# A decoder block on one core: attention scores computed twice, the second time with keys as weights, in place of transposed probabilities

## What was changed

The scores are computed as before, and the maxima are taken from them. Then the same products are computed a second time into the same banks, with the keys as weights and the queries streamed, so that (head, key) lies on the partitions and tokens along the columns (`turned_scores_of`); this is done in the step of the first scores, behind the second maximum and ahead of the transposition of the maxima. The negated maxima are added in 16 smaller matmuls, with the roles of the two operands exchanged (`less_maxima`), and the exponential writes `probT` itself. The four quarters of transposes, and the four copies, are gone. GpSimd's next keys (`kblk`) wait for the turned scores and not for the first ones. The shared expert's wait for both halves of the exponential (`prob_done`) stays.

```diff
 # GpSimd
                     if not first(n):
-                        pool.wait_ge(S["s_done"], n)
+                        pool.wait_ge(S["turned_done"], n)
                     pool.tensor_tensor(kblk[:] ...
 # ScalarE, probabilities(t, h)
                 if h == 0 and not first(t):
-                    act.wait_ge(S["tp_done"], 4 * t)
-                act.activation(prob[:, 1024 * h:1024 * h + 1024], scores[:, 1024 * h:1024 * h + 1024],
+                    act.wait_ge(S["av_done"], t)
+                if first(t):
+                    act.wait_ge(S["wosum_done"], 1)
+                act.activation(probT_flat[:, 1024 * h:1024 * h + 1024], scores[:, 1024 * h:1024 * h + 1024],
                                ACT.Exp, scale=XSCALE).then_inc(S["prob_done"], 1)
-            def quarter(t, q, bank):
-                act.wait_ge(S["tp_done"], 4 * t + q + 1)
-                act.activation(probT[:, 4 * q:4 * q + 4, :].rearrange("p c q -> p (c q)"), bank[:], ACT.Copy) \
-                    .then_inc(S["tpA_ev"], 1)
...
                     probabilities(c, 1)
-                    quarter(c, 1, B7)
...
-                if live(2):
-                    quarter(c, 3, B7)
 # VectorE
-            def quarter(t, q):
-                dve.wait_ge(S["tp_done"], 4 * t + q + 1)
-                dve.tensor_copy(probT[:, 4 * q:4 * q + 4, :].rearrange("p c q -> p (c q)"), B4[:]).then_inc(S["tpD_ev"], 1)
...
-                if live(2):
-                    quarter(c, 0)
...
-                if live(2):
-                    quarter(c, 2)
 # TensorE
-            def quarter(bank, q):
-                for j in range(4):
-                    cc = 4 * q + j
-                    last = pe.transpose(bank[:, j * P:j * P + P], prob[:, cc * P:cc * P + P], ident[:])
-                return last
+            def turned_scores_of():
+                for f in range(2):
+                    for j in range(2):
+                        for s_ in range(2):
+                            q = slice(SEQ * s_, SEQ * s_ + SEQ)
+                            for r_ in range(4):
+                                g = slice(32 * r_, 32 * r_ + 32)
+                                o = D * f + P * j + SEQ * s_
+                                last = pe.matmul(SB[r_][:, o:o + SEQ],
+                                                 kblk[g, f, s_, 2 * j:2 * j + 2, :].rearrange("p h k -> p (h k)"), qT[g, f, q],
+                                                 start=f == 0 and j == 0 and s_ == 0, stop=False, skip_group_check=True)
+                return last
+            def less_maxima(half):
+                for o in range(0, 512, P):
+                    for r_ in (2 * half, 2 * half + 1):
+                        g = slice(32 * r_, 32 * r_ + 32)
+                        last = pe.matmul(SB[r_][:, o:o + P], inj[g, o:o + P], mT[g, :], start=False, stop=True,
+                                         skip_group_check=True)
+                return last
...
 # TensorE, step: the four quarters at its start are gone, with their waits
-                    quarter(B4, 0).then_inc(S["tp_done"], 1)
...
-                    quarter(B7, 1).then_inc(S["tp_done"], 1)
...
-                    pe.wait_ge(S["tpD_ev"], 2 * c + 1)
-                    quarter(B4, 2).then_inc(S["tp_done"], 1)
-                    pe.wait_ge(S["tpA_ev"], 2 * c + 1)
-                    quarter(B7, 3).then_inc(S["tp_done"], 1)
...
                 if live(2):
-                    pe.wait_ge(S["tpD_ev"], 2 * c + 2)
+                    pe.wait_ge(S["prob_done"], 2 * c + 1)
                     pe.wait_ge(S["vblk_ev"], 2 * c + 2)
+                    if live(0):
+                        pe.wait_ge(S["v1_ev"], a + 1)
+                    else:
+                        pe.wait_ge(S["o2T_ev"], c)
                     av(0)
...
                 if live(2):
-                    pe.wait_ge(S["tpA_ev"], 2 * c + 2)
+                    pe.wait_ge(S["prob_done"], 2 * c + 2)
                     av(1).then_inc(S["av_done"], 1)
...
                 if live(1):
+                    pe.wait_ge(S["max_done"], 2 * b + 2)
+                    turned_scores_of().then_inc(S["turned_done"], 1)
                     pe.wait_ge(S["mlo_done"], b + 1)
...
                     next_qkv(a + 1)
                 if live(1):
                     pe.wait_ge(S["mT_ev"], b + 1)
-                    for r_ in range(4):
-                        g = slice(32 * r_, 32 * r_ + 32)
-                        last = pe.matmul(SB[r_], mT[g, :], inj[g, :], start=False, stop=True, skip_group_check=True)
-                        if r_ % 2:
-                            last.then_inc(S["inj_done"], 1)
+                    for half in range(2):
+                        less_maxima(half).then_inc(S["inj_done"], 1)
```

More of the change, by code:

```diff
@@ L226, in decoder_kernel @@
             "sil_done slot4_done slotE_done slotf_done slots_done supg_done supu_done sw_in t_step "
-            "tabTp_done tab_done table_step tcols_done tok_done tpA_ev tpD_ev tp_done up_done v1_ev vT1_ev "
+            "tabTp_done tab_done table_step tcols_done tok_done turned_done up_done v1_ev vT1_ev "
             "v_done vblk_ev vblk_set w1_in wo_in wosumD_step wosumP_step wosum_done wout_done wrec_done "
@@ L1109, in scores_of @@
                                              kblk[g, f, s_, :, :].rearrange("p h k -> p (h k)"),
-                                             start=f == 0, stop=False, skip_group_check=True)
+                                             start=f == 0, stop=f == 1, skip_group_check=True)
                 return last
@@ L1172, in step @@
                     last.then_inc(S["gate_done"], 1)
-                if live(2):
+                if drain(n, 2):
                     pe.wait_ge(S["prob_done"], 2 * c + 2)
-                    pe.wait_ge(S["tpD_ev"], 2 * c + 1)
-                    quarter(B4, 2).then_inc(S["tp_done"], 1)
-                    pe.wait_ge(S["tpA_ev"], 2 * c + 1)
-                    quarter(B7, 3).then_inc(S["tp_done"], 1)
-                if drain(n, 2):
                     shared_up(INLOOP)
@@ L1221, in step @@
                     pe.wait_ge(S["oT1_ev"], a + 1)
-                    if live(2):
-                        pe.wait_ge(S["tpA_ev"], 2 * c + 2)
-                    elif live(1):
+                    if live(1):
                         pe.wait_ge(S["ks_done"], a)
```

## The program it belongs to

```python
x = x + attn(layernorm(x))
x = x + xattn(layernorm(x), ctx, pos)
x = x + ffn(layernorm(x))             # 16 experts, 4 per token, and a shared expert

def xattn(x, ctx, pos):
    q = rope((x @ Wq).reshape(b, n, 32, 8), pos)
    k, v = split(ctx @ Wkv); k = rope(k, pos)
    logits = einsum('bqhd,bkhd->bhqk', q, k) / sqrt(8)
    w = softmax(logits, axis=-1)
    return einsum('bhqk,bkhd->bqhd', w, v).reshape(b, n, 256) @ Wout + bout
```

## Baseline

| | us |
|---|---|
| median of 3 runs (lowest, highest) | 686.22 (683.49, 686.51) |
| the profiled execution's own time | 685.13 |
| its span in the profile | 683.3 |
| TensorE matmul busy | 537.8 (79%) |
| VectorE busy | 373.3 (55%) |
| ScalarE busy | 277.8 (41%) |
| GpSimd busy | 278.4 (41%) |
| granted TensorE clock, mean | 0.925 |
| matmuls that transpose `prob`, busy (256 records) | 40.6 |

### Profiler output for the unedited kernel

How to read it: one execution, slowest core, us unless ns; L and a number is a source line. 1 busy time by engine, 2 the same in 40 slices (tenths; PEclk the granted TensorE clock), 3 DMA queues, 4 the chain that set the end, 5 groups by cost and what they waited for, 6 DMA issues and landing times.

```text
span 683.3 us, 16244 instructions
## 1 busy us (share of the span) xinstructions
PE 537.8 (79%) x5337; PEld 419.9 (61%) x5338; DVE 373.3 (55%) x1330; ACT 277.8 (41%) x741; POOL 278.4 (41%) x274
## 2 busy tenths in 40 slices
PE   2077778888889888898877774199999999999950
PEld 1056666777678776777656663067666666666730
DVE  5546887777877788777887342023233233223325
ACT  2444445565455655466433410033333333333310
POOL 1312224454335533355243240035555555555550
PEclk9579999999999999999989868599999999999975
DMA  9420222122221222122251012336656656666649
GB/s 275 165 82 13 60 63 91 38 92 85 69 68 62 92 77 76 59 70 94 68 188 46 34 49 76 111 69 104 104 95 98 107 97 98 101 103 96 103 67 348
DMA packets 63406, 64.72 MB, mean 95 GB/s; under 512 B 16240, under 2 KB 57456, under 8 KB 63216
## 3 DMA queue, kind: packets, MB, share of 16 engines
q1 hardware_dynamic: 48608, 43.55, 21.0%
q0 software_dynamic: 14448, 19.31, 17.1%
q10 hardware_dynamic: 288, 1.05, 0.5%
HBM read 35.65 MB, written 28.23 MB: 93 GB/s over the span
## 4 chain that ended last, share of the span: by engine, by line
PE 66%; DVE 11%; ACT 7%; issue 6%; SPq 5%; DMA 4%; POOL 0%; DVEq 0%; POOLq 0%
PE scores L1351 14%; PE scores L1360 13%; PE scores L1130 6%; PE bank L1208 5%; PE bank L1081 5%; PE bank L1093 5%; DVE mS L985 4%; PE bank L1075 3%; PE scores L1367 3%; PE bank L1140 2%; PE bank L1118 2%; ACT prob L536 2%; PE scores L1108 2%; PE scores L1140 1%; PE bank L1228 1%
## 5 line engine op out<-in xcount | busy, mean ns | idle before, releaser
L1351 PE MATMUL scores<-up_s,xn1T 128*128 x316 | 108.5, 467 | 0.6 <-ACT xn1T L649 0.6
L486 POOL DMA_INDIRECT acc<-cosT,sinT x40 | 62.4, 1559 | 86.3 <-DVE cosT L1043 78.5
L1360 PE MATMUL scores<-down_s,xn2T 88*128 x316 | 89.7, 407 | 1.6 <-DVE cosT L1043 1.5
L461 POOL DMA_INDIRECT routed<-xrow,sloti x64 | 63.1, 986 | 62.4 <-DVE sloti L821 47.8
L445 POOL TENSOR_TENSOR kT<-kr,ks 128x256 f32<-128x256 f32 x16 | 11.6, 724 | 172.0 <-DVE ks L992 172.0
L486 POOL DMA_INDIRECT acc<-cosT,probT x39 | 60.6, 1554 | 43.1 <-DVE cosT L1043 37.4
L1360 PEld LDWEIGHTS scores<-down_s,xn2T 88*128 88x128 f32 x316 | 54.0, 191 | 20.7 <-issue 14.6
L1351 PEld LDWEIGHTS scores<-up_s,xn1T 128*128 128x128 f32 x316 | 54.7, 193 | 18.2 <-issue 2.0
L1038 DVE TENSOR_TENSOR xn<-xn,scores 128x176 f32<-128x176 f32 x79 | 26.8, 339 | 63.1 <-ACT xn L653 63.1
L657 ACT ACTIVATE xn2T<-scores 88x256 f32<-88x256 f32 x79 | 30.0, 379 | 72.3 <-PE scores L1367 72.3
L1081 PE MATMUL bank<-ident,prob 128*128 128x128 f32 x256 | 40.6, 296 | 16.4 <-ACT prob L536 15.6
(11 more groups left out here) (199 smaller groups left out, 1164.7 us busy)
## 6 DMA issues: line engine op xcount, KB each, us to landing
up_s<-in_upw SPq DMA_DIRECT2D x16, 352.0 KB
sinT<-routed SPq DMA_DIRECT2D x40, 136.5 KB, 2.5
probT<-routed SPq DMA_DIRECT2D x39, 136.5 KB, 2.5
acc<-zeros SPq DMA_DIRECT2D x34, 128.0 KB
down_s<-in_downw SPq DMA_DIRECT2D x16, 176.0 KB
routed<-pad SPq DMA_DIRECT2D x17, 136.5 KB
ctxV<-in_ctxT SPq DMA_DIRECT2D x32, 64.0 KB, 2.1
xn3T_all<-acc SPq DMA_DIRECT2D x4, 512.0 KB, 5.7
```

The lines of the kernel that those rows point to most:

```text
L461: pool.indirect_dma_start(routed, bass.IndirectOffsetOnAxis(ap=sloti[:, k:k + 1], axis=0), xrow[:], None).then_inc(S["scattered"], 16)
L486: pool.indirect_dma_start(acc[k % 2], bass.IndirectOffsetOnAxis(ap=xg[k][:, D:D + 1].bitcast(I32), axis=0), y[k], None, compute_op=ALU.add ...
L1351: last = pe.matmul(SB[0][:, 0:2 * INTER], xgT[:, h * P:h * P + P], up_s[:, bass.ds(e, 1), h, :].rearrange("p a n -> p (a n)"), start=h == ...
L1360: last = pe.matmul(SB[1][:, 0:D], aT[:, h, :], down_s[:, bass.ds(e, 1), h, :].rearrange("p a n -> p (a n)"), start=h == 0, stop=h == 1)
```

## Timing with the edit

Slower: a run takes 0.91% more time than it did.

The change made the kernel slower: a median of 694.11 us over 20 runs (685.56 to 701.82), against 683.80 (681.76 to 689.71) for the kernel before beside it; the ratio is 1.0091, with a 95% interval of 1.0065 to 1.0117. The ratio goes by the fast runs and leaves out the six of the changed kernel that took 696.55 us and more, over 1.5% above its shortest, so it is smaller than the ratio of the two medians, 1.015. The forecast was 673 us. The runs of the changed kernel are spread twice as wide as those of the kernel before (16.3 us against 8.0), and the likely reason for that turns out to be the reason for the slowdown.

What follows compares the result with a forecast made beforehand. The prediction took a chain of waits alternating between TensorE and VectorE's maxima as the bound. Eleven steps 0.85 us shorter (9.3 us), plus 5 us for five others, less 1 us in the first, made 13 us: 673 us, range 664 to 684.

Steps and rivals of the forecast that it cites:

- from the end of the key and value products to the shared expert: Step with a shared expert: without the transposes it starts some 2.75 us after the products, not 4.44; 1.7 us saved.
- delay of the products by the turned product, net of a wait that was there: After the last maximum: 1.3 us of turned scores, of which TensorE would have waited 0.48 anyway; about 0.85 us added.
- That the transposes lay on the chain, and what taking them away saves: Between products and shared expert: exponential and sixteen transposes fill 4.44 us; removing the transposes saves 1.7 us a step.
- The price of the turned product: Turned scores on TensorE, ahead of the products: estimated at 1.3 us by columns loaded and streamed.
- the pessimistic case: Turned scores: weight loads don't overlap, 64 loads at about 53 ns take 3.4 us; about 705 us; slower by over 0.5%: 0.09.
- The steps without a shared expert: Five steps outside the eleven: estimated 5 us gained in all, less 1 us in the first step, which only pays.
- The slack of a microsecond on VectorE: Row maxima and statistics on VectorE, in between: lose two copies and have over a microsecond of slack.
- The strongest way to the other side: Row groups' weight loads don't overlap: each step loses over a microsecond, about 705 us; slower by over 0.5%: 0.09.

## Review

### Why the prediction was wrong

The forecast was 673 us, from a step with a shared expert that gets 0.85 us shorter, eleven times, and 4 us net from the others. Measured were 694.11 us. The main cause of the slowdown is TensorE's clock: in six of the eleven profiled steps it fell to 1.2 GHz and the shared expert's first products took 4.57 us in place of 2.94, together 9.8 us. With the three waits ahead of these products in each step, of 1.07, 0.66 and 0.48 us, filled by transposes that nobody needs, the clock stayed at 2.4 GHz, all steps took 21.6 us, and the kernel took 683.55 us, 0.998 of the kernel before. And there was next to no gain to begin with, 0.05 us a step at full clock and not 0.85, above all because the turned product (the second computation of the scores) takes 2.01 us and not 1.3.

Point by point, for a step with a shared expert at full clock:

| term | forecast, us | measured, us |
|---|---|---|
| from the end of the key and value products to the shared expert | -1.7 | 4.44 to 2.70: -1.74 |
| delay of the products by the turned product, net of a wait that was there | +0.85 | from the last maximum to the transposition of the maxima 0.48 to 2.05: +1.57 |
| the shared expert's 24 records, full clock | 0 | 2.68 to 2.94: +0.26 |
| the products themselves, and the rest of the step up to the last maximum | 0 | 1.64 to 1.57 and 12.41 to 12.36: -0.12 |
| the step (the sum is off by 0.02 from rounding) | -0.85 | 21.66 to 21.61: -0.05 |
| the same step when the clock falls | not foreseen | a further +1.63 |

**That the transposes lay on the chain, and what taking them away saves: right.** The wait for both halves of the exponential then ended last, as said. With the transposes gone and no turned product in their place, a step took 20.2 us in place of 21.66 and the kernel 673.12 (0.985 of the kernel before): the removal alone brought most of what had been hoped for from the whole change.

**The price of the turned product: mis-sized.** The estimate of 1.3 us is what loaded and streamed columns give if they simply add: 64 records of 192 columns, scaled from the first scores, 32 records of 320 columns in 1.12 us, make 1.34. Cutting the streamed columns in half left it at 1.99 us, cutting the weight columns in half brought it to 1.16. So 64 loads of 128 columns cost 31 ns each (2.01 / 64): less than the 53 ns of the pessimistic case, where nothing overlaps, and more than the 20 ns that the estimate came to. The rows that it went by, with 64 and 32 weight columns per load, do not tell loading and streaming apart.

**The steps without a shared expert: right at the end, wrong in the sum.** The forecast was 5 us less in these five steps and 1 us more in the first, 4 net; measured are 1.8 less and 1.6 more, 0.2 net. At the end, where the last tile's exponential started 4.87 us before the shared expert, it now starts 1.99 us before it, a gain of 2.88 as forecast. In the first step behind the eleven nothing was gained (19.47 us, then 19.61): TensorE there waits 1.37 us for VectorE's subtraction of the gate's maximum. The slack of a microsecond on VectorE was there only where the shared expert's products covered it. The next step even grew from 17.61 to 19.75 us, most of it a query product at half clock (3.71 us in place of 1.98).

**The clock: left out.** The forecast took the granted clock of 1.00 for these steps as given, and put what the change does to it at nothing. The removed transposes had kept TensorE busy for part of the time in which ScalarE worked; whether that is what held the clock is not shown, for TensorE waited longer before the change than after it (3.1 us a step, 1.51 of them in one piece, against 2.7 and at most 1.07). The strongest way to the other side was taken to be weight loads that do not overlap, 705 us; the slower outcome came by the clock instead.

How far the cause is shown: wide matmuls of the same duration in place of the turned product kept the falls (695.9 us), so the small shape is not needed for them; twelve transposes behind the products alone moved the fall to the place right behind the turned product (688.11 us); only with the wait for the maximum filled too did it vanish. So the falls explain the time, and work in the waits removes the falls. What stays open is why they came with this change: the kernel before waited more and had none; without the turned product the waits were as long or longer (up to 1.6 us) and one step in eleven fell, in the shortest of four executions; with half of the turned product's weight columns two in eleven fell. Open is also why a given step falls and the next, with the same instructions, does not. The run times of the changed kernel, from 685.56 to 701.82 us, span 16.3 us, about ten falls of 1.63; that they are made of more or fewer falls is likely, and the mean granted clock fits it (0.932 in the seven shortest runs, 0.920 in the other thirteen), but of one execution only are the steps known.

The difference of the two profiled spans, 9.8 us, by stretches of the chain: 1.9 ahead of the first turned product (1.0 of it a query product at lower clock, 3.78 against 2.78 us), 1.6 for the first turned product, -1.1 for the next two steps, 9.1 for the eleven steps with a shared expert, -0.7 for the steps after them up to the last tile's shared expert, and -0.9 at the end of the pipeline and behind it.

### What to carry to other kernels

Work on TensorE that fills a wait may be holding its clock: before you remove it, look at the granted clock of the stretch, at what else TensorE does there, and price the stretch at half clock as well. When two operands change places, count weight columns and streamed columns apart: small float32 matmuls with many weight columns and few streamed ones pay for their loads. A product that is computed twice must be cheaper than what it replaces on the chain, and not in busy time: 40.6 us of transposes went, 32 us of turned products (16 of 2.01) came, and a step with a shared expert gained 0.05 us.

### What the runs showed of the hardware

In a kernel whose steps have no wait of TensorE above 1.07 us, and 2.7 us of waits in 21.6, the granted clock fell to 1.2 GHz in six steps of eleven, and 24 records took 4.57 us in place of 2.94. The kernel before, with 3.1 us of waits a step and up to 1.51 in one piece, stayed at 2.4 GHz, so the length of the waits does not decide it alone. 21 transposes of 0.11 us per step in the waits, which compute nothing, kept the clock at 2.4 GHz and made the kernel faster (694.11 us to 683.55, or 1.0091 to 0.998 of the kernel before). The clock fell in some steps and not in others with the same instructions, and the run times of such a kernel are spread more widely (16.3 us, against 8.0 for the kernel before and 6.2 in ten runs with the waits filled).

In float32, 64 loads of 32 rows by 128 columns in four row groups took 2.01 us with 64 streamed columns and 1.99 with 32; with 64 weight columns they took 1.16 (one run each with half).
